# Reordering VectorE's queue in a two-layer kernel with a gated state-space scan

## Chip, cores, metric

The kernel runs on one Trainium2 chip, on all eight NeuronCores, with one launch and no exchange between the cores. Each core works on two of the sixteen sequences. The metric is the device time of the slowest core in microseconds (us); the time of a kernel is the median over runs.

## What is computed

Two residual layers stand one behind the other on x (16 sequences of 128 tokens, width 128, float32). The first is a graph attention of four rounds; its scores are chosen by edge type. The second, in which the change lies, is a gated state-space layer:

```python
xr, gate = jnp.split(x @ W_in.T, 2, axis=-1)
xc = silu(causal_conv(xr + t_emb, W_conv) + b_conv)
xn = layernorm(xc) * ln_g + ln_b
Bm, Cm, dt = jnp.split(xn @ W_xproj.T, 3, axis=-1)
dt = jnp.tanh(dt @ W_dt.T + b_dt) * 0.01
Ad = 1.0 + dt * -jnp.tanh(A_log)
Bd = Bm * jnp.minimum(norm(xn), 1.0)
def step(h, inputs):
    ad, bd, xt, ct = inputs
    h = jnp.clip(h * ad[:, :, None] + bd[:, :, None] * xt[:, None, :], -10.0, 10.0)
    return h, jnp.einsum('bd,bdh->bh', ct, h)
y = scan(step) + D * xn
x = x + (y * silu(gate)) @ W_out.T
```

The state has 16 numbers for each of 256 channels, and it is clipped at every one of the 128 steps.

## The kernel before

**Engines and queues.** The program is written out by hand: each of the five engines has its own list of instructions (blocks `tensor`, `vector`, `scalar`, `gpsimd`, `sync`), carried out in that order, and semaphores hold an instruction until its inputs are there. A wait holds everything behind it on the same engine. There is no planner; the order of the lists is the schedule.

**The first layer** takes some 55 us: eight slots (four rounds by two sequences) of matmuls on TensorE, the maximum over edge types on VectorE, exponentials and copies on ScalarE. Then come, for each sequence b (0 and 1), the convolution, the norm, the projections and the decay products, which give the tiles XN, BT, CT, TRI (`tri` scaled by the capped norm) and Y3.

**The scans.** 16 states by 256 channels make 4,096 recurrences for a sequence, laid out as 128 partitions by 32 groups. Four groups make a *unit*, so a sequence has eight units, and units 0 to 7 are sequence 0, units 8 to 15 sequence 1. Dividing by the running product of the decays turns each recurrence into a clipped running sum. For each unit u there are these steps, each on its own engine:

1. E: the outer product of XN and BT, 128 x 512. Units 5 to 7 and 12 to 15 (`ACT_RUNS`) get it from ScalarE, one state's column of all units of the run at a time, 16 instructions for a sequence (`outer_states`, instruction at L1063). Units 0, 8, 9, 10 get it from VectorE (`outer_dve`), the rest from GpSimd (`outer_pool`); both through the helper whose instruction is at L280. `e_engine` says which.
2. TensorE's `upper(u)` multiplies E by TRI (prefix sums, 4 matmuls, which the profile shows as 8 rows) into one of four PSUM banks and adds the upper bound (Y3 by BITS). It waits for E and for the scan of unit u-4, which frees the bank.
3. ScalarE's `upper(u)` copies the bank to HI (the upper limits).
4. TensorE's `lower(u)`, issued behind `upper(u+1)`, adds the lower bound to the bank.
5. VectorE's `scan(u)` (L986) runs the clipped running sum over bank and HI into V, one of six buffers.
6. GpSimd's `weigh(u)` (L285) multiplies V by the output weights CR, back into HI. VectorE does it for unit 15 (`weighted`).
7. TensorE's `collect(u)` sums HI over the states into the output y of its half: units 0 to 3 make half 0 of sequence 0, 4 to 7 half 1, and so on.

Between these, TensorE runs `side[u]` behind unit u: the second sequence's preparation in pieces, the collections, and three parts that the change is about. `skip_part(b)` (XD by the identity) waits for XD from GpSimd, MT from VectorE (`causal(b)`: the product of the causal part, from PSUM, by TRI) and CR from ScalarE; `add_linear(b)` follows with MT by XQ. `rows_of_bc(1)` (L609, L610) turns B and C of sequence 1 and waits for `first_states(1)` on VectorE (three small instructions). `project_out(b, c)` multiplies Z, VectorE's gated half (`gate(b, c)`), by the output matrix; `result(b)` adds the residual and lets the output go.

`stay_warm(n, bank)` issues n matmuls of zeros (tile `idle`, 128 x 512, bf16), whose result nobody reads; `WARM` lists the six places. The last one stands between `turn_products(0)` and `first_factors(0)`, just ahead of unit 0. `first_factors(0)` waits for two small rows (FIRST) from ScalarE.

VectorE's list in the stretch of the change, before:

```python
scan(3); all_parts(1); outer_dve(8); scan(4); outer_dve(9); scan(5); first_states(1)
scan(6); outer_dve(10); scan(7); scan(8); causal(1); gate(0, 0)
scan(9) ... scan(12); gate(0, 1); scan(13); scan(14); scan(15)
weighted(15); result(0); gate(1, 0); gate(1, 1); result(1)
```

ScalarE's list, before, with `E x n` for `outer_states(0, ..., n)`:

```python
E x 2; upper(0); turned(1); E x 2; upper(1); keep_rows(0); E x 2; step_size(1)
upper(2); keep_weights(0); squares(1); first_decays(1); E x 3; upper(3); E x 3
first_part(1); upper(4); E x 4; second_part(1); running_sums(1); first_inputs(1); upper(5)
```

Of the kernel before, what the change touches and what calls it, by code (L numbers as in the profile page):

```python
# [48 lines left out]
MAGIC = 1597463007.0  # L49
ROOT_STEPS = 3  # L50
NV = 6
WARM = (8, 3, 2, 2, 2, 2)
ACT_RUNS = ((5, 8), (12, 16))
NBANKS = 4
STRIP = 32
# [30 lines left out]
def build_program(nc, xT, adj, w128, mask, rows, ind, bits, small, w16, out):  # L86
    with ExitStack() as ctx:
# [162 lines left out]
        def e_engine(u):  # L250

            if any(lo <= u < hi for lo, hi in ACT_RUNS):
                return "act"
            return "dve" if u in (0, 8, 9, 10) else "pool"

        E_ORDER = {k: [u for u in range(UNITS) if e_engine(u) == k] for k in ("act", "pool", "dve")}

# [46 lines left out]
        def _(pe):  # L304
# [268 lines left out]
            def collects(a, b):  # L573

                for u in range(a, b):
                    collect(u)
# [49 lines left out]
            def project_out(b, c):  # L626

                pe.wait_ge(s["z_ready"], OC * b + c + 1)
                x = mm(bank[4 + b][:, S:2 * S], w("wout", c * D, (c + 1) * D), Z[:, b, c * S:(c + 1) * S], c == 0, c == OC - 1)
                if c == OC - 1:  # L630
                    x.then_inc(s["out_product"], 1)
# [32 lines left out]
                    3: lambda: (turn_decay(1), first_inputs_everywhere(1)), 4: lambda: turn_products(1), 5: lambda: (skip_part(0), add_linear(0)),  # L664
                    6: lambda: first_factors(1), 7: lambda: (rows_of_bc(1), collects(0, 3)),
                    8: lambda: (weights_everywhere(1), linear_part(1), collect(3)), 9: lambda: (skip_part(1), add_linear(1)),
                    11: lambda: collects(4, 8), 13: lambda: [project_out(0, c) for c in range(OC)], 15: lambda: collects(8, 12)}
            for u in range(UNITS):
                upper(u)
                if u >= 1:  # L670
# [10 lines left out]
        def _(v):  # L681
# [273 lines left out]
            def outer_dve(u):  # L955
                v.wait_ge(s["bt_ready"], u // UPB + 1)
                v.wait_ge(s["xn_ready"], u // UPB + 1)
                if u == 0:
                    for first in (0, GU // 2):
                        outer(nc.vector, 0, first, GU // 2).then_inc(s["e_dve_ready"], 1)  # L960
                else:
                    outer(nc.vector, u).then_inc(s["e_dve_ready"], 1)

            def causal(b):
                v.wait_ge(s["mt_product"], b + 1)
                v.wait_ge(s["tri_ready"], b + 1)
                tt(MT[:, b, :], bank[4 + b][:, 256:256 + S], TRI[:, b, :], ALU.mult).then_inc(s["mt_ready"], 1)
# [11 lines left out]
            def scan(u):  # L979

                v.wait_ge(s["lo_product"], u + 1)
                if u >= NV:
                    v.wait_ge(s["q_ready"], u - NV + 1)
                if u % UPB == 0:
                    v.wait_ge(s["start_ready"], u // UPB + 1)
                nc.vector.tensor_tensor_scan(V[:, u % NV, :], scan_bank(u), HI[:, u, :], 0.0, ALU.max, ALU.min).then_inc(s["v_ready"], 1)  # L986
# [47 lines left out]
            causal(0)  # L1034
            scan(3)
            all_parts(1)
            outer_dve(8)
            scan(4)
            outer_dve(9)
            scan(5)  # L1040
            first_states(1)
            scan(6)
            outer_dve(10)
            scan(7)
            scan(8)
            causal(1)
            gate(0, 0)
            for u in range(UPB + 1, UNITS):
                scan(u)
                if u == UPB + 4:  # L1050
                    gate(0, 1)
            v.wait_ge(s["v_ready"], UNITS)
            v.wait_ge(s["cr_ready"], B)
            weighted(nc.vector, UNITS - 1).then_inc(s["q_last_ready"], 1)
            result(0)
            gate(B - 1, 0)
            gate(B - 1, 1)
            result(B - 1)

# [1 line left out]
        def _(act):  # L1061
# [96 lines left out]
            def keep_weights(b):  # L1158
                act.wait_ge(s["cr_product"], b + 1)
                a_(CR[:, b, :], bank[6 + b][:, 256:256 + S], ACT.Copy).then_inc(s["cr_ready"], 1)  # L1160
# [38 lines left out]
            first_inputs(0)  # L1199
            gate_tanh(1)  # L1200
            second_part(0)
            outer_states(0, 0, 2)
            upper(0)
            turned(1)
            outer_states(0, 2, 2)
            upper(1)
            keep_rows(0)
            outer_states(0, 4, 2)
            step_size(1)
            upper(2)  # L1210
            keep_weights(0)
            squares(1)
            first_decays(1)
            outer_states(0, 6, 3)
            upper(3)
            outer_states(0, 9, 3)
            first_part(1)
            upper(4)
            outer_states(0, 12, 4)
            second_part(1)  # L1220
            running_sums(1)
            first_inputs(1)
# [17 lines left out]
        @block.gpsimd  # L1240
        def _(pool):
            tt, ts = nc.gpsimd.tensor_tensor, nc.gpsimd.tensor_scalar
            for i, x in enumerate((1.0, 1.0, -1.0, -0.5, 0.5)):
                x = nc.gpsimd.memset(consts[:, i:i + 1], x)
            x.then_inc(s["consts_ready"], 1)
            nc.gpsimd.memset(zero[:], 0.0).then_inc(s["zeroed"], 1)
            nc.gpsimd.memset(X1[:, :, 0:PAD], 0.0).then_inc(s["x1_padded"], 1)
            nc.gpsimd.memset(Y3[:], 0.0).then_inc(s["y3_blank"], 1)
            pool.wait_ge(s["bits_loaded"], 16)
            nc.gpsimd.tensor_copy(IDENT[:], ident_bf).then_inc(s["ident_ready"], 1)  # L1250
            pool.wait_ge(s["w6_loaded"], 16)
            nc.gpsimd.tensor_copy(REPEYE[:].rearrange("p (n c) -> p n c", c=CG), w("sel", 0, CG).rearrange("p (o c) -> p o c", o=1).broadcast_to((P, NST, CG))
                                  ).then_inc(s["repeye_ready"], 1)
            pool.wait_ge(s["alog_tanh"], 1)
            ts(nA[:, 1, :], nA[:, 0, :], -0.01, None, ALU.mult).then_inc(s["na_ready"], 1)  # L1255
            pool.wait_ge(s["small_loaded"], 16)
            tt(TE[:], cond_rows, conv_rows.rearrange("p (o c) -> p o c", o=1).broadcast_to((TAPS + 1, B, DI)), ALU.mult).then_inc(s["te_ready"], 1)
            pool.wait_ge(s["rows_loaded"], 16)
            pool.wait_ge(s["w6_loaded"], 16)
            for k in range(TAPS):  # L1260
                tt(WIN4[:, k, :], w("winx"), row("conv", k * DI, (k + 1) * DI), ALU.mult).then_inc(s["win4_ready"], 1)
            def reorder(b, c):

                pool.wait_ge(s["xn_ready"], b + 1)
                nc.gpsimd.tensor_copy(XQ[:, b, c * P:(c + 1) * P].rearrange("p (g j q) -> p j g q", j=GU, q=CG),
                                      XN[:, b, c * P:(c + 1) * P].rearrange("p (j g q) -> p j g q", j=GU, q=CG)).then_inc(s["xq_ready"], 1)

            def skip(b):

                pool.wait_ge(s["xq_ready"], OC * (b + 1))  # L1270
                tt(XD[:, b, :], XQ[:, b, :], row("dskip"), ALU.mult).then_inc(s["xd_ready"], 1)

            def norm_root(b):

                pool.wait_ge(s["variance_ready"], b + 1)
                tt(root[:, 0, b:b + 1], root_of[:, 0, b:b + 1], consts[:, 3:4], ALU.pow).then_inc(s["norm_root"], 1)  # L1276

            def cap_root(b):

                pool.wait_ge(s["squares_summed"], b + 1)  # L1280
                ts(root_of[:, 1, b:b + 1], ssq[:, b:b + 1], 1.0, None, ALU.min).then_inc(s["square_capped"], 1)
                pool.wait_ge(s["square_capped"], b + 1)
                tt(root[:, 1, b:b + 1], root_of[:, 1, b:b + 1], consts[:, 4:5], ALU.pow).then_inc(s["cap_root"], 1)

            pool.wait_ge(s["consts_ready"], 1)
            norm_root(0)
            cap_root(0)
            def outer_pool(u):

                pool.wait_ge(s["bt_ready"], u // UPB + 1)  # L1290
                pool.wait_ge(s["xn_ready"], u // UPB + 1)
                outer(nc.gpsimd, u).then_inc(s["e_pool_ready"], 1)

            def weigh(u):

                pool.wait_ge(s["cr_ready"], u // UPB + 1)
                pool.wait_ge(s["v_ready"], u + 1)
                weighted(nc.gpsimd, u).then_inc(s["q_ready"], 1)

            pool.wait_ge(s["rest_ready"], 1)  # L1300
            outer_pool(1)
            outer_pool(2)
            norm_root(1)
            outer_pool(3)
            outer_pool(4)
            for c in range(OC):
                reorder(0, c)
            skip(0)
            weigh(0)
            cap_root(1)  # L1310
            weigh(1)
            weigh(2)
            weigh(3)
            outer_pool(11)
            weigh(4)
            reorder(1, 0)
            weigh(5)
            reorder(1, 1)
            weigh(6)
            skip(1)  # L1320
            for u in range(7, UNITS - 1):
                weigh(u)
# [98 lines left out]
```

## Time and profile before

| what | value |
|---|---|
| median of 3 runs | 109.36 us (108.2 to 110.13) |
| profiled execution | 109.03 us, span 107.2 us (core 1, the slowest) |
| spans of the eight cores | 102.8 to 107.2 us |
| mean granted TensorE clock of the cores | 0.919 (core 1) to 0.990 (core 7) |
| busy: TensorE / VectorE / ScalarE / GpSimd | 92.7 / 66.5 / 40.3 / 35.8 us |
| chain that ended last, by engine | TensorE 69%, VectorE 10%, DMA 8%, issue 5% |

The profile is of one execution, on the slowest of its cores; times in its rows are counted from that core's first instruction. What a run takes beside the span lies ahead of the first and behind the last instruction. "Busy" for TensorE counts pipelined matmuls from issue to end, so 86% of the span is not 86% of its peak. An idle time in brackets is that of the engine before the row, with the instruction that ended it; a releaser called "issue" means that the profile shows no wait. The granted clock 1.00 is 2.4 GHz, 0.50 is 1.2 GHz.

### The profile page before, as it was taken

To read this page: it belongs to the slowest core of one execution; us is meant where nothing else is said; L and a number is where in the kernel's file an instruction comes from. 1 tells how busy PE (TensorE), PEld (TensorE's weight loads), DVE (VectorE), ACT (ScalarE), POOL (GpSimd) and SP (SyncE) were. 2 spreads that over 40 slices of the span, in tenths; PEclk is the share of its full clock that TensorE was granted. 3 is DMA by queue.
4 is the path that set the end of the run, shared out by engine and by line. 5 is a ranking of instruction groups with operands and counts; after the bars stand their busy time and mean duration, and the time that the engine had idled before them with its cause. 6 is when DMAs were issued, how large, how long until landed. Compare 5 with 4: busy or idle time off the path is not lost.

```text
span 107.2 us, 1987 instructions; the slowest of 8 cores (102.8 to 107.2 us)
## 1 busy us (share of the span) xinstructions
PE 92.7 (86%) x727; PEld 72.3 (67%) x727; DVE 66.5 (62%) x187; ACT 40.3 (38%) x124; POOL 35.8 (33%) x52
## 2 busy tenths in 40 slices
PE   6971799989999999999999899994999959959751
PEld 2540696957888887977777689882966657838420
DVE  5410512666877976875657693969997555584951
ACT  5030001042252443233324636899555746322200
POOL 3000101000039100000002179596699940863800
PEclk9995555599999999999999967999999999999999
DMA  3999880000000000000000000000000000000000
GB/s 46 179 237 225 295 326 9 0 0 6 3 0 0 0 6 3 0 0 0 6 0 0 0 0 0 0 0 3 6 0 3 0 0 6 0 0 0 6 24 24
DMA packets 1948, 3.79 MB, mean 35 GB/s; under 512 B 241, under 2 KB 1154, under 8 KB 1938
## 3 DMA queue, kind: packets, MB, share of 16 engines
q1 hardware_dynamic: 1440, 3.21, 10.8%
q10 hardware_dynamic: 498, 0.44, 2.1%
q8 instruction: 6, 0.10, 0.4%
q14 instruction: 4, 0.03, 0.1%
HBM read 3.52 MB, written 0.13 MB: 34 GB/s over the span
## 4 chain that ended last, share of the span: by engine, by line
PE 69%; DVE 10%; DMA 8%; issue 5%; ACT 3%; POOL 2%; ACTq 0%; DVEq 0%; POOLq 0%
PE banks L306 67%; DMA ADJ<-adj 8%; DVE V L986 2%; DVE ES L766 1%; POOL HI L285 1%; ACT E L1063 1%; DVE Z L689 1%; PE banks L405 1%; ACT L1063 1%; DVE NM L686 1%; ACT HI L1063 1%; POOL root L1276 1%; DVE OUT L683 1%; DVE ia L901 0%; DVE XN L689 0%
## 5 line engine op out<-in xcount | busy, mean ns | idle before, releaser
L986 DVE TENSOR_TENSOR_SCAN V<-banks,HI 128x512 f32<-128x512 f32 x16 | 19.4, 1215 | 9.9 <-PE banks L306 9.4
L285 POOL TENSOR_TENSOR HI<-V,CR 128x512 f32<-128x512 f32 x15 | 19.6, 1306 | 10.4 <-DVE V L986 9.0
L306 PE MATMUL banks<-TRI,E 128*128 128x128 f32 x128 | 18.9, 295 | 1.5 <-ACT E L1063 1.5
L306 PEld LDWEIGHTS banks<-TRI,E 128*128 128x128 f32 x128 | 17.0, 205 | 2.6 <-issue 2.1
L1063 ACT ACTIVATE HI<-banks 128x508 f32<-128x508 f32 x16 | 9.5, 593 | 15.1 <-PE banks L306 14.9
L1063 ACT ACTIVATE E<-XN,BT 128x96 f32<-128x96 f32 (+1 forms) x32 | 10.1, 376 | 0.0
L306 PE MATMUL banks<-Y,BITS 128*128 128x512 bf16 x32 | 9.9, 387 | 0.0
L306 PE MATMUL banks<-XC,W 128*128 128x128 f32 x44 | 9.6, 301 | 0.0
L766 DVE TENSOR_REDUCE ES<-banks 128x128 f32<-128x512 f32 x8 | 5.5, 691 | 6.4 <-PE banks L306 6.4
L306 PE MATMUL banks<-idle 128*128 128x512 bf16 x19 | 7.8, 545 | 1.0 <-DVE idle L691 1.0
L1276 POOL TENSOR_TENSOR root<-root_of,consts 128x1 f32<-128x1 f32 x2 | 1.1, 561 | 21.0 <-DVE root_of L686 21.0
L306 PEld LDWEIGHTS banks<-XC,W 128*128 128x128 f32 x44 | 7.1, 204 | 0.1
L280 POOL TENSOR_TENSOR E<-XN,BT 128x512 f32<-128x512 f32 x5 | 5.7, 1164 | 2.9 <-DVE banks L689 2.9
L1063 ACT ACTIVATE PT<-banks 128x128 f32<-128x128 f32 x8 | 2.2, 277 | 11.6 <-PE banks L405 11.6
L306 PE MATMUL banks<-HI,W 128*32 128x128 f32 x128 | 4.9, 278 | 0.8 <-POOL HI L285 0.8
L306 PE MATMUL banks<-XT,W 128*128 128x128 f32 (+1 forms) x22 | 5.3, 327 | 0.0
L1063 ACT ACTIVATE VT<-banks,pvb,pv 128x128 f32<-128x128 f32 x8 | 3.6, 453 | 4.0 <-PE banks L306 4.0
L1255 POOL TENSOR_SCALAR nA<-nA 128x16 f32<-128x16 f32 x1 | 0.3, 288 | 13.9 <-ACT nA L1063 13.9
L306 PEld LDWEIGHTS banks<-HI,W 128*32 128x32 f32 x128 | 3.1, 109 | 2.6 <-POOL HI L285 1.3
L689 DVE SCALAR_TENSOR_TENSOR PP<-banks,W,PL 128x128 f32<-128x128 f32 x8 | 2.8, 349 | 3.0 <-PE banks L306 2.9
L306 PEld LDWEIGHTS banks<-idle 128*128 128x128 bf16 x19 | 2.2, 137 | 3.5 <-issue 2.3
L1063 ACT ACTIVATE EX<-EL,nmax 128x128 f32<-128x128 f32 x8 | 3.2, 401 | 3.2 <-DVE nmax L775 3.2
(178 smaller groups left out, 184.3 us busy)
## 6 DMA issues: line engine op xcount, KB each, us to landing
ROWS<-rows SPq DMA_DIRECT2D x1, 912.0 KB, 10.6
W<-w SPq DMA_DIRECT2D x2, 384.0 KB, 7.0
W<-w SPq DMA_DIRECT2D x1, 512.0 KB, 11.0
W<-w SPq DMA_DIRECT2D x1, 320.0 KB, 10.2
W<-w SPq DMA_DIRECT2D x1, 288.0 KB, 9.9
XT<-xT ACTq DMA_DIRECT2D x1, 128.0 KB, 5.8
ADJ<-adj ACTq DMA_DIRECT2D x1, 128.0 KB, 8.6
W<-w SPq DMA_DIRECT2D x1, 128.0 KB, 8.8
```

The costliest lines, as they stand in the source:

```text
L280: return e.tensor_tensor(E[:, u, first * P:(first + groups) * P].rearrange("p (g n c) -> p g n c", n=NST, c=CG), x4, b4, ALU.mult)
L285: return e.tensor_tensor(HI[:, u, :].rearrange("p (g t) -> p g t", g=GU), V[:, u % NV, :].rearrange("p (g t) -> p g t", g=GU), CR[:, u // ...
L306: return nc.tensor.matmul(o, a, b, start=start, stop=stop, **k)
L405: nc.tensor.transpose(bank[U_BANK[n % B]][:, TP], PR[:, n, :], ident).then_inc(s["p_turned"], 1)
L683: return nc.vector.tensor_tensor(o, a, b, op)
L686: return nc.vector.tensor_scalar(o, a, s1, s2, op0) if op1 is None else nc.vector.tensor_scalar(o, a, s1, s2, op0, op1)
L689: return nc.vector.scalar_tensor_tensor(out=o, in0=a, scalar=sc, in1=b, op0=op0, op1=op1)
L766: nc.vector.tensor_reduce(ES[:, n, :], banks[:, 0:TYPES, cols(n % B)].rearrange("p k j -> p j k"), AX.X, ALU.max).then_inc(s["es_ready"], 1)
L986: nc.vector.tensor_tensor_scan(V[:, u % NV, :], scan_bank(u), HI[:, u, :], 0.0, ALU.max, ALU.min).then_inc(s["v_ready"], 1)
L1063: return nc.scalar.activation(o, i, f, bias=bias, scale=scale, **k)
L1255: ts(nA[:, 1, :], nA[:, 0, :], -0.01, None, ALU.mult).then_inc(s["na_ready"], 1)
L1276: tt(root[:, 0, b:b + 1], root_of[:, 0, b:b + 1], consts[:, 3:4], ALU.pow).then_inc(s["norm_root"], 1)
```

## The change

Five edits, all of order or place; no instruction is added but two zero matmuls, and none is left out.

- `WARM`'s last number is 4, not 2.
- E of unit 8 is made by GpSimd, between the weighings of units 2 and 3, no longer by VectorE.
- VectorE's list: `outer_dve(9)` stands behind `scan(6)`, `causal(1)` and `outer_dve(10)` behind `scan(7)` and ahead of `scan(8)`; `gate(0, 1)` follows `scan(11)`; `result(0)` and `gate(1, 0)` follow `scan(14)`.
- ScalarE's 16 columns of E for units 5 to 7 are spread 4, 3, 2, 3, 4, all ahead of the copy of unit 4.
- TensorE collects units 8 to 10 behind unit 14, and only unit 11 behind unit 15.

```diff
@@ -49,7 +49,7 @@
 MAGIC = 1597463007.0
 ROOT_STEPS = 3
 NV = 6
-WARM = (8, 3, 2, 2, 2, 2)
+WARM = (8, 3, 2, 2, 2, 4)
 ACT_RUNS = ((5, 8), (12, 16))
 NBANKS = 4
 STRIP = 32
@@ -251,7 +251,7 @@
 
             if any(lo <= u < hi for lo, hi in ACT_RUNS):
                 return "act"
-            return "dve" if u in (0, 8, 9, 10) else "pool"
+            return "dve" if u in (0, 9, 10) else "pool"
 
         E_ORDER = {k: [u for u in range(UNITS) if e_engine(u) == k] for k in ("act", "pool", "dve")}
 
@@ -664,7 +664,7 @@
                     3: lambda: (turn_decay(1), first_inputs_everywhere(1)), 4: lambda: turn_products(1), 5: lambda: (skip_part(0), add_linear(0)),
                     6: lambda: first_factors(1), 7: lambda: (rows_of_bc(1), collects(0, 3)),
                     8: lambda: (weights_everywhere(1), linear_part(1), collect(3)), 9: lambda: (skip_part(1), add_linear(1)),
-                    11: lambda: collects(4, 8), 13: lambda: [project_out(0, c) for c in range(OC)], 15: lambda: collects(8, 12)}
+                    11: lambda: collects(4, 8), 13: lambda: [project_out(0, c) for c in range(OC)], 14: lambda: collects(8, 11), 15: lambda: collect(11)}
             for u in range(UNITS):
                 upper(u)
                 if u >= 1:
@@ -1034,26 +1034,26 @@
             causal(0)
             scan(3)
             all_parts(1)
-            outer_dve(8)
             scan(4)
-            outer_dve(9)
             scan(5)
             first_states(1)
             scan(6)
+            outer_dve(9)
+            scan(7)
+            causal(1)
             outer_dve(10)
-            scan(7)
             scan(8)
-            causal(1)
             gate(0, 0)
             for u in range(UPB + 1, UNITS):
                 scan(u)
-                if u == UPB + 4:
+                if u == UPB + 3:
                     gate(0, 1)
+                if u == UNITS - 2:
+                    result(0)
+                    gate(B - 1, 0)
             v.wait_ge(s["v_ready"], UNITS)
             v.wait_ge(s["cr_ready"], B)
             weighted(nc.vector, UNITS - 1).then_inc(s["q_last_ready"], 1)
-            result(0)
-            gate(B - 1, 0)
             gate(B - 1, 1)
             result(B - 1)
 
@@ -1199,24 +1199,23 @@
             first_inputs(0)
             gate_tanh(1)
             second_part(0)
-            outer_states(0, 0, 2)
+            outer_states(0, 0, 4)
             upper(0)
             turned(1)
-            outer_states(0, 2, 2)
+            outer_states(0, 4, 3)
             upper(1)
             keep_rows(0)
-            outer_states(0, 4, 2)
+            outer_states(0, 7, 2)
             step_size(1)
             upper(2)
             keep_weights(0)
+            outer_states(0, 9, 3)
             squares(1)
             first_decays(1)
-            outer_states(0, 6, 3)
             upper(3)
-            outer_states(0, 9, 3)
+            outer_states(0, 12, 4)
             first_part(1)
             upper(4)
-            outer_states(0, 12, 4)
             second_part(1)
             running_sums(1)
             first_inputs(1)
@@ -1310,6 +1309,7 @@
             cap_root(1)
             weigh(1)
             weigh(2)
+            outer_pool(8)
             weigh(3)
             outer_pool(11)
             weigh(4)
```

## Rows read from the trace of the kernel before

**Rows 1.** TensorE's timeline, core 1: start, us, instruction, [idle before <-releaser]

```profile
74.38 1.13 PE L306 MATMUL banks<-TRI,E 128*128 128x128 f32 x8 [1.45 <-ACT E L1063]
...
75.78 0.61 PE L306 MATMUL banks<-IDENT,XD 128*128 128x128 f32 x4
...
76.67 1.06 PE L306 MATMUL banks<-TRI,E 128*128 128x128 f32 x8
...
80.31 0.27 PE L609 MATMUL banks<-IDENT,BT 128*16 128x128 f32 x1
...
87.06 0.68 PE L306 MATMUL banks<-IDENT,XD 128*128 128x128 f32 x4 [1.54 <-issue]
...
96.19 0.49 PE L306 MATMUL banks<-Z,W 128*128 128x128 f32 x2 [1.28 <-DVE Z L689]
...
99.25 1.08 PE L306 MATMUL banks<-HI,W 128*32 128x128 f32 x32
...
103.51 0.42 PE L306 MATMUL banks<-HI,W 128*32 128x128 f32 x8
```

**Rows 2.** ScalarE's timeline, core 1: last columns of E, sequence 0

```profile
73.08 1.16 ACT L1063 ACTIVATE E<-XN,BT 128x96 f32<-128x96 f32 x4
```

**Rows 3.** VectorE's timeline on core 1, 56 to 108 us

```profile
61.93 0.26 DVE L689 SCALAR_TENSOR_TENSOR banks<-p,W,inv 48x128 f32<-48x128 bf16 x1
...
73.44 0.92 DVE L689 SCALAR_TENSOR_TENSOR banks<-p,W,inv 48x128 f32<-48x128 bf16 x1
74.27 0.27 DVE L683 TENSOR_TENSOR MT<-banks,TRI 128x128 f32<-128x128 f32 x1
...
75.84 0.68 DVE L280 TENSOR_TENSOR E<-XN,BT 128x512 f32<-128x512 f32 x1
...
79.89 0.28 DVE L689 SCALAR_TENSOR_TENSOR HI<-banks,UCUT 128x32 f32<-128x32 f32 x1
...
86.69 0.27 DVE L683 TENSOR_TENSOR MT<-banks,TRI 128x128 f32<-128x128 f32 x1
...
95.87 0.27 DVE L689 SCALAR_TENSOR_TENSOR Z<-banks,GATE 128x128 f32<-128x128 f32 x1
98.04 3.88 DVE L986 TENSOR_TENSOR_SCAN V<-banks,HI 128x512 f32<-128x512 f32 x3 [1.91 <-PE banks L306]
101.95 0.69 DVE L285 TENSOR_TENSOR HI<-V,CR 128x512 f32<-128x512 f32 x1
...
102.76 0.28 DVE L689 SCALAR_TENSOR_TENSOR Z<-banks,GATE 128x128 f32<-128x128 f32 x1
```

**Rows 4.** The page's costliest groups: busy, mean ns, then idle before

```profile
L1063 ACT ACTIVATE HI<-banks 128x508 f32<-128x508 f32 x16 | 9.5, 593 | 15.1 <-PE banks L306 14.9
```

**Rows 5.** GpSimd's timeline on core 1: the weighings of units 2 and 3

```profile
72.93 1.27 POOL L285 TENSOR_TENSOR HI<-V,CR 128x512 f32<-128x512 f32 x1 [0.17 <-DVE V L986]
75.82 1.83 POOL L285 TENSOR_TENSOR HI<-V,CR 128x512 f32<-128x512 f32 x1 [1.62 <-DVE V L986]
```

**Rows 6.** TensorE's timeline on core 1, 54 to 75 us

```profile
60.78 0.60 PE L306 MATMUL banks<-idle 128*128 128x512 bf16 x2
61.60 0.60 PE L306 MATMUL banks<-consts,FIRST 1*128 1x2 f32 x4 [0.22 <-ACT FIRST L1063]
...
67.12 1.06 PE L306 MATMUL banks<-TRI,E 128*128 128x128 f32 x8
```

**Rows 7.** Windows of cores 1, 7 and 1; PEclk stands third from last

```profile
57.00:75.00 18.00, 16.20 (x102) 13.30 (x102) 13.46 (x40) 12.49 (x42) 11.19 (x15) 0.91 0.00 0
...
57.00:75.00 18.00, 16.03 (x117) 13.12 (x116) 15.14 (x41) 13.34 (x44) 12.96 (x16) 1.00 0.01 1
...
7.50:21.70 14.20, 11.15 (x52) 9.02 (x51) 4.41 (x26) 0.49 (x2) 0.58 (x2) 0.52 0.56 171
```

**Rows 8.** TensorE's timeline on core 7, 58 to 74 us

```profile
60.39 0.60 PE L306 MATMUL banks<-consts,FIRST 1*128 1x2 f32 x4 [0.22 <-ACT FIRST L1063]
...
64.61 1.06 PE L306 MATMUL banks<-TRI,E 128*128 128x128 f32 x8
```

## Prediction

> **What bounds the kernel now.** Read the chain that ended last first: most of it is TensorE's. That says which engine to follow, not what there is to gain. So the next view is TensorE's own timeline through the sixteen units, and there the reader looks for brackets, for a row with idle time before it. Between 72 and 100 us three are over a microsecond: 1.45 us before unit 5's prefix products, ended by ScalarE's E; 1.54 us before the second XD products, put down to "issue"; 1.28 us before the second product of Z, ended by VectorE [rows 1]. For each, the timeline of the engine that ends it says what it did instead. ScalarE wrote its last four columns of E from 73.08 to 74.24, behind unit 4's copy [rows 2]. "Issue" is VectorE in truth: MT of sequence 1 ends at 86.96, and the XD products start at 87.06; MT stood behind the scan of unit 8 [rows 1, 3]. Half 1 of sequence 0's Z ends at 96.14, behind the scan of unit 12 [rows 3]. The three waits sum to 4.27 us. At the very end there is a fourth: the collection of unit 15 starts at 103.51, though VectorE's weighing, its input, ended at 102.64; it stands behind a product of a Z that was made from 102.76 on [rows 1, 3].
>
> **The change, part by part.** Times are those of the profiled core; I follow the wait that ends last from place to place.
>
> *ScalarE's outer products.* Sixteen columns of E serve units 5 to 7. The last four now stand ahead of unit 4's copy, not behind it; a column takes 0.29 us (1.16 for four [rows 2]). The columns pulled ahead of the first copies go where ScalarE sits idle: 15.1 us in all before its sixteen copies, nearly all of it for TensorE [rows 4]. At unit 4 the cover is thinnest: four columns stand there instead of three, so the copy may be 0.29 us late, which TensorE notices only behind unit 5's prefix products, a microsecond on. Without cover the price would be 0.29 us a column, 1.16 at most. So unit 5 starts at 74.38 - 1.45 = 72.95 or so. What is late next: 1.40 us behind its start come the XD products of sequence 0 (74.38 and 75.78 now [rows 1]), so at 74.35, and they wait for sequence 0's MT, which VectorE ends at 74.54 [rows 3], its order up to there being unchanged. XD and MT products took 0.89 us (75.78 to 76.67), so unit 6 starts near 75.5 instead of 76.67. Of 1.45 us, 1.2 is kept.
>
> *Unit 8's product to GpSimd, unit 9's later.* TensorE cannot turn B and C of sequence 1 (80.31 [rows 1]) before VectorE's first states, which end at 80.17 [rows 3]. VectorE worked from 75.84 to there, two outer products among it, each some 0.6 us of its queue (0.68 with its tail [rows 3]). Both leave that stretch: 80.17 - 1.2 = 78.97. TensorE, 1.2 us early, arrives at 79.1. So the 1.2 us passes through; without this part it would be lost here. On GpSimd the new product lies in a hole: GpSimd idles 1.62 us before the weighing of unit 3 [rows 5]. What this product takes there no row shows; the nearest rows are operations of the same size, 1.27 us alone and 1.83 beside VectorE [rows 5]. I take 1.27, as VectorE has no outer product left there. Unit 8 asks for it near 80.2, over 4 us later, so both ends cost TensorE nothing. Behind it on GpSimd stand the weighings; their readers, the collections, come behind the turn at 79.1.
>
> *MT of sequence 1 ahead of unit 10's product and unit 8's scan.* TensorE is free for the XD products at 87.06 - 1.54 = 85.52 now, so at 84.3 after the shift. VectorE's scan of unit 7 ends near 83.05 then, and MT (0.27 [rows 3]) at 83.3. The wait is gone: 84.35 instead of 87.06, together 2.7 us. Late next is XD itself, from GpSimd, or the product for unit 10, needed at 85.3.
>
> Here the two engines collide. The VectorE operation at 73.44 has two operands in SBUF and took 0.92 us while a weighing ran, its twin at 61.93 took 0.26; and the weighing of unit 3 took 1.83 beside VectorE's outer product against 1.27 for the one before it [rows 3, 5]. The products of units 9 and 10 now meet a busy GpSimd and may wait 0 to 1.27 us each. I take 0.66, the measured case. Unit 9's wait lies ahead of the scan of unit 7, which cannot start before 81.8, so it is hidden; unit 10's delays the scan of unit 8, and TensorE asks for that scan four units later.
>
> By the Trainium skill's GPSIMD Engine Reference (section Key points) GpSimd shares its SBUF interfaces with VectorE and contends with instructions that have two SBUF inputs. The scans, which read one operand from PSUM, are spared by that rule, and their rows agree (1.29 us each from 98.04 on); both moved products are exposed to it, and at the worst it adds what rival 2 prices.
>
> *Z of sequence 0 one scan earlier.* Its second product starts at 96.19 now. The scan of unit 11 moves with TensorE by 2.7 us. Z was made at 95.87, behind two scans, so behind one of them (1.24 us less) it would be made at 95.87 - 1.24 - 2.7 = 91.93, and the product starts at 92.2: 4.0 us early in all.
>
> *The tail.* Collections 8 to 10 now stand ahead of unit 15: thirty-two matmuls took 1.08 us [rows 1], so twenty-four take 0.8, and they delay unit 15 and the scan of unit 14: 3.2 us early remain. That scan, the second of three at 1.29 us from 98.04, ends at 100.6 now, so at 97.4. The result and Z, some 0.45 us of VectorE's time, then come ahead of the last scan: 97.85 to 99.1; the weighing (0.69 [rows 3]) ends at 99.8. The collection of unit 15 follows at once, at 99.8 instead of 103.51: 3.7 us. Behind it the order is unchanged. So the early result and Z cost 0.45 us in front of the last scan and win the 0.87 between 102.64 and 103.51.
>
> *Two more zero matmuls, and the clock.* From 60.78 on two such matmuls took 0.60 us, then TensorE idled 0.22 us for ScalarE's first rows [rows 6]. Two more take 0.2 to 0.3 each; 0.22 is covered, so they cost 0 to 0.4 us; I take 0.1. What they may give back: on core 1 the mean granted clock from 57 to 75 us was 0.91, on core 7 it was 1.00 [rows 7] (four of the eight cores show the one, four the other). A share of 0.09 of 18 us, at half the clock, is 3.2 us at 1.2 GHz instead of 2.4. The price is read by comparing the two cores: from the first-factor products to unit 2's, core 1 took 67.12 - 61.60 = 5.52 us, core 7 64.61 - 60.39 = 4.22 [rows 6, 8]. That is 1.30 us, and the slowest core paid it. Ahead of the fall TensorE ran tiny products with waits between them, and the added matmuls stand in just that place. Whether they suffice no row shows: the gain is 0 or 1.3. I take 1.3, since half of the cores passed the place at full clock even with two.
>
> **Sum.** The profiled execution took 109.03 us, of which 107.2 are the span. 109.03 - 3.7 + 0.1 - 1.3 = 104.1. It lay 0.3 under the median of 109.36, so against that I forecast 104.4.
>
> **Rivals.**
> 1. *The clock falls all the same*, and the added matmuls do nothing. For: nothing in the trace shows how much work would hold it. Against: four matmuls instead of two just ahead of the fall. 104.4 + 1.3 = 105.7.
> 2. *GpSimd is late with XD.* For: the collisions. If both VectorE products wait the full 1.27 us, 0.6 more than taken, and stretch GpSimd's operations by 0.56 (1.83 - 1.27), the XD products start some 0.85 us later: 105.3; with rival 1, 106.6. Against: GpSimd's hole of 1.62 us.
> 3. *The scans take the place of the waits.* Sixteen scans stand in one queue with their copies, and only unit 8's shift of 1.2 us might survive: 109.36 - 1.2 = 108.2. Against: VectorE still idles 1.91 us before unit 13's scan [rows 3].
> 4. *Slower: TensorE stays at 1.2 GHz for long.* The place is the first units, where the XD products get a new wait of 0.2 us or more. The price is 1.30 us for 3.2, or 0.41 us for each microsecond at that clock. Early in the program core 1 ran 14.2 us at 0.52 [rows 7]; such a stretch would cost 5.8: 109.36 - 3.7 + 5.8 - 1.3 = 110.2. It decides from 12.3 us on, (3.7 + 1.3) / 0.41. Against: in the units the waits get shorter, not longer.
>
> **How the numbers follow.** Forecast 0.57, its own range 103.4 to 105.2 (the zero matmuls' 0 to 0.4, 1.45 kept at unit 5 instead of 1.2, half a microsecond for the tail). Rival 1: 0.25. Rival 2: 0.11, half of it with rival 1. Rival 3: 0.04. Rival 4: 0.03. The range from 103.0 to 106.4 leaves out rivals 3 and 4, half of rival 2 and some of the forecast's edges. A measurement of this kernel can tell about 2% from no change, here 107.2 us. Faster than that are the forecast and rivals 1 and 2: 0.93. Within 2% lie rival 3 and most of rival 4: 0.05. Slower by over 2%, a longer stretch than rival 4's: 0.02.
>
> **What would show it.** In the changed profile: no idle time for ScalarE's E before unit 5, but 0.2 to 0.8 us for VectorE's MT before the first XD products; no idle time over half a microsecond before the second ones; Z's wait at its second product under 0.3 us; the collection of unit 15 released by VectorE's weighing; the granted clock at 2.4 GHz from 57 to 75 us on all cores. The prediction is wrong if the XD products wait for GpSimd by over a microsecond, or if the scans follow one another without gaps from unit 4 on.

## The result and the profile after

The changed kernel takes 103.62 us (median; 103.09 to 103.86), the kernel before 108.88 us in the runs beside it: a ratio of 0.953, 95% interval 0.945 to 0.961. A second look, beside other runs of the kernel before, gave 103.68 us and 0.959 (0.955 to 0.964). The forecast was 104.4, with a range from 103.0 to 106.4.

The profiled execution took 103.73 us, its slowest core (core 1) 101.9. First TensorE's timeline of that core, where the three waits stood; columns are start, us, engine, line, instruction, and in brackets the idle time before it.

```profile
59.88 1.04 PE L306 MATMUL banks<-idle 128*128 128x512 bf16 x4
60.84 0.60 PE L306 MATMUL banks<-consts,FIRST 1*128 1x2 f32 x4
...
65.06 1.06 PE L306 MATMUL banks<-TRI,E 128*128 128x128 f32 x8
...
70.80 1.16 PE L306 MATMUL banks<-TRI,E 128*128 128x128 f32 x8
...
72.58 0.68 PE L306 MATMUL banks<-IDENT,XD 128*128 128x128 f32 x4 [0.20 <-issue]
...
73.55 1.06 PE L306 MATMUL banks<-TRI,E 128*128 128x128 f32 x8
...
77.19 0.27 PE L609 MATMUL banks<-IDENT,BT 128*16 128x128 f32 x1
...
82.23 0.61 PE L306 MATMUL banks<-IDENT,XD 128*128 128x128 f32 x4
...
89.63 0.82 PE L306 MATMUL banks<-Z,W 128*128 128x128 f32 x4
90.29 1.06 PE L306 MATMUL banks<-TRI,E 128*128 128x128 f32 x8
...
96.81 0.43 PE L306 MATMUL banks<-HI,W 128*32 128x128 f32 x8 [1.29 <-POOL HI L285]
...
97.69 0.66 PE L306 MATMUL banks<-HI,W 128*32 128x128 f32 x8
98.75 0.79 PE L306 MATMUL banks<-Z,W 128*128 128x128 f32 x2 [0.41 <-DVE Z L689]
```

Set beside [rows 1], the brackets are what the reader is to look for. Unit 5 (70.80) has none, where it had 1.45; the XD products of sequence 0 behind it (72.58) have a new one of 0.20. The second XD products (82.23) lost their 1.54, and the four matmuls of Z (89.63) run as one row, where 1.28 us lay between two and two. To compare places, count from unit 2's prefix products (67.12 before [rows 6], 65.06 here), from which both kernels run at the full clock until the last matmuls: unit 5 started 7.26 us after it and now 5.74, unit 6 9.55 and 8.49, the turn of B and C 13.19 and 12.13, the second XD products 19.94 and 17.17. So 1.52, 1.06, 1.06 and 2.77 us are won at these places.

VectorE's timeline shows where its pieces went:

```profile
72.21 0.28 DVE L683 TENSOR_TENSOR MT<-banks,TRI 128x128 f32<-128x128 f32 x1
...
73.78 2.52 DVE L986 TENSOR_TENSOR_SCAN V<-banks,HI 128x512 f32<-128x512 f32 x2
...
76.77 0.28 DVE L689 SCALAR_TENSOR_TENSOR HI<-banks,UCUT 128x32 f32<-128x32 f32 x1
...
78.27 1.03 DVE L280 TENSOR_TENSOR E<-XN,BT 128x512 f32<-128x512 f32 x1
...
81.06 0.27 DVE L683 TENSOR_TENSOR MT<-banks,TRI 128x128 f32<-128x128 f32 x1
81.25 0.68 DVE L280 TENSOR_TENSOR E<-XN,BT 128x512 f32<-128x512 f32 x1
...
89.64 0.27 DVE L689 SCALAR_TENSOR_TENSOR Z<-banks,GATE 128x128 f32<-128x128 f32 x1
...
94.13 1.22 DVE L986 TENSOR_TENSOR_SCAN V<-banks,HI 128x512 f32<-128x512 f32 x1 [1.09 <-PE banks L306]
95.27 0.26 DVE L683 TENSOR_TENSOR OUT<-banks,X 128x128 f32<-128x128 f32 x1
95.45 0.28 DVE L689 SCALAR_TENSOR_TENSOR Z<-banks,GATE 128x128 f32<-128x128 f32 x1
95.65 1.21 DVE L986 TENSOR_TENSOR_SCAN V<-banks,HI 128x512 f32<-128x512 f32 x1
96.89 0.69 DVE L285 TENSOR_TENSOR HI<-V,CR 128x512 f32<-128x512 f32 x1
...
99.59 0.29 DVE L683 TENSOR_TENSOR OUT<-banks,X 128x128 f32<-128x128 f32 x1 [0.89 <-PE banks L306]
```

MT of sequence 0 ends at 72.49, just ahead of the XD products (72.58) that now wait for it. The scans of units 4 and 5 follow one another (73.78, two in one row) with no outer product between them. The first states end at 77.05, and TensorE's turn starts at 77.19. MT of sequence 1 ends at 81.33, 0.9 us before it is asked for. Z of sequence 0 (89.64) stands behind one scan, and the result and Z of sequence 1 (95.27, 95.45) ahead of the last one. The scan of unit 14 (94.13) waits 1.09 us for TensorE.

GpSimd's timeline, same core:

```profile
72.10 1.11 POOL L280 TENSOR_TENSOR E<-XN,BT 128x512 f32<-128x512 f32 x1
73.76 1.27 POOL L285 TENSOR_TENSOR HI<-V,CR 128x512 f32<-128x512 f32 x1 [0.55 <-DVE V L986]
...
80.64 0.73 POOL L1270 TENSOR_TENSOR XD<-XQ,ROWS 128x256 f32<-128x256 f32 x1
81.32 1.73 POOL L285 TENSOR_TENSOR HI<-V,CR 128x512 f32<-128x512 f32 x1
...
95.49 1.26 POOL L285 TENSOR_TENSOR HI<-V,CR 128x512 f32<-128x512 f32 x1 [1.05 <-DVE V L986]
```

Unit 8's product lies in the hole before the weighing of unit 3, which still waits 0.55 us for VectorE, and that weighing takes 1.27 instead of 1.83 [rows 5]. XD is done at 81.37. The last row is the weighing of unit 14; it ends at 96.75, and the collection of unit 14 on TensorE (96.81) had waited 1.29 us for it.

The clock, in windows (the third number from the end is the granted clock): core 1 from 55 to 75 us, then the same core at the end.

```profile
55.00:75.00 20.00, 19.48 (x136) 15.37 (x134) 16.46 (x45) 14.48 (x48) 14.28 (x19) 1.00 0.01 1
...
95.00:97.00 2.00, 0.71 (x24) 0.41 (x21) 1.97 (x5) 0.00 (x0) 1.26 (x1) 1.00 0.15 41
97.00:99.90 2.90, 2.13 (x20) 1.00 (x12) 1.17 (x3) 0.00 (x0) 0.00 (x0) 0.57 0.00 0
```

From 55 to 75 us it is 1.00, on all eight cores, where four of them had 0.91 [rows 7]. But it falls at the end: 0.57 is the mean from 97.0 on, 1.00 up to 97.4 and 0.50 behind it. The last collection takes 0.66 us and the last product 0.79; they took 0.42 [rows 1] and 0.49 before.

**Where the 5.3 us went**, from 109.03 to 103.73, between the profiled executions:

| stretch of the slowest core | before | after | change |
|---|---|---|---|
| start of the span to the first-factor products | 61.60 | 60.84 | -0.76 |
| first-factor products to unit 2's prefix products | 5.52 | 4.22 | -1.30 |
| unit 2's prefix products to the last result | 37.76 | 34.53 | -3.23 |
| outside these | 4.15 | 4.14 | 0.0 |

Each stretch runs from the start of a row to the start of a row. The last result is VectorE's last row, 99.59 after and, before:

```profile
104.88 0.29 DVE L683 TENSOR_TENSOR OUT<-banks,X 128x128 f32<-128x128 f32 x1 [0.58 <-PE banks L306]
```

The first line is chance for the most part, since the lists ahead of it are the same but for the zero matmuls: the first-factor products start between 58.2 and 61.6 us on the cores of the kernel before and between 59.2 and 61.0 on those of the changed one, and the two added matmuls lengthen it by 0.14 us (from 0.82 to 0.96 between the first zero matmul and the first-factor products).

The second and the third line carry the experiments, since they hardly scatter. On a core at full clock the second is 4.22 in every profile, and the third is 37.76 in the kernel before and 33.95 in the changed one, on every core whose clock lasts to the end. Below, "unit 2 to the last result" is this third line.

### The profile page after: what moved, and what is told of

Read it like the earlier page. It is cut to its first block, busy times and chain, and to the rows that moved or that the text cites. A ratio compares the mean times of both kernels' runs of the same rounds, so it can differ in the third digit from the quotient of the medians.

```text
span 101.9 us, 1991 instructions; the slowest of 8 cores (99.8 to 101.9 us)
## 1 busy us (share of the span) xinstructions
PE 91.8 (90%) x729; PEld 70.4 (69%) x729; DVE 66.0 (65%) x186; ACT 39.9 (39%) x124; POOL 36.5 (36%) x53
## 4 chain that ended last, share of the span: by engine, by line
PE 72%; DVE 10%; DMA 8%; issue 3%; POOLq 1%; ACT 1%; POOL 1%; ACTq 0%; DVEq 0%
PE banks L306 70%; DMA ADJ<-adj 8%; DVE ES L766 1%; POOLq L87 1%; DVE NM L686 1%; DVE V L986 1%; ACT L1063 1%; PE banks L405 1%; POOL root L1275 1%; DVE PP L689 0%; DVE ia L901 0%; DVE XN L689 0%; DVE st L854 0%; DVE XS L689 0%; DVE R L686 0%
## 5 line engine op out<-in xcount | busy, mean ns | idle before, releaser
L306 PE MATMUL banks<-TRI,E 128*128 128x128 f32 x128 | 17.8, 282 | 0.0
L306 PEld LDWEIGHTS banks<-TRI,E 128*128 128x128 f32 x128 | 15.7, 191 | 1.2 <-issue 0.8
L280 POOL TENSOR_TENSOR E<-XN,BT 128x512 f32<-128x512 f32 x6 | 6.4, 1075 | 2.8 <-DVE banks L689 2.8
L306 PE MATMUL banks<-HI,W 128*32 128x128 f32 x128 | 5.4, 287 | 1.3 <-POOL HI L285 1.3
```

What stands on the lines that cost most here:

```text
L280: return e.tensor_tensor(E[:, u, first * P:(first + groups) * P].rearrange("p (g n c) -> p g n c", n=NST, c=CG), x4, b4, ALU.mult)
L306: return nc.tensor.matmul(o, a, b, start=start, stop=stop, **k)
```

## The experiments

Ten variants of one of the two kernels, and the changed kernel once more. What all of them gave (the third line on cores whose clock lasts to the end; ratios against the kernel before in the same runs). The runs are from several chips, on which the kernel before took 108.39 to 109.11 us, so between rows the ratio says more than the time:

| variant | unit 2 to the last result, us | time, us | ratio, 95% interval |
|---|---|---|---|
| changed, two zero matmuls | 33.97 | 104.83 | 0.968 (0.963 to 0.973) |
| before, four zero matmuls | 37.76 | 107.41 | 0.991 (0.987 to 0.995) |
| before, ScalarE's list alone | 37.73 | 108.45 | 0.997 (0.993 to 1.002) |
| changed, MT of sequence 1 late | 35.73 | 105.82 | 0.971 (0.967 to 0.976) |
| changed, unit 8 on VectorE | 34.37 | 104.42 | 0.958 (0.953 to 0.963) |
| changed, Z of sequence 0 late | 35.27 | 106.09 | 0.975 (0.970 to 0.980) |
| changed, early result and Z undone | 34.48 | 104.48 | 0.968 (0.959 to 0.978) |
| changed, collections 8 to 11 late | 32.96 | 102.81 | 0.949 (0.944 to 0.953) |
| changed, zero matmuls in the tail | 33.94 | 103.03 | 0.954 (0.949 to 0.959) |
| changed, tail packed | 32.78 | 102.23 | 0.944 (0.939 to 0.950) |
| changed, again | 33.94 | 103.68 | 0.959 (0.955 to 0.964) |

### The clock: two zero matmuls or four

```diff
-WARM = (8, 3, 2, 2, 2, 4)
+WARM = (8, 3, 2, 2, 2, 2)
```

> The changed kernel with two zero matmuls ahead of unit 0 instead of four. Theory (the two added ones hold the clock): from 55 to 75 us the mean granted clock is 0.9 again on some of the cores, each of these takes 1.3 us more from the first-factor products to unit 2's (5.5 instead of 4.2), and the time is 0.4 to 1.3 us above the changed kernel's 103.6. Rival (the new order holds it, or the fall was chance): 1.00 on all cores, 103.6.

Windows of cores 0 and 1, 55 to 75 us, of the changed kernel with two:

```profile
55.00:75.00 20.00, 19.45 (x130) 15.92 (x129) 15.64 (x40) 14.12 (x45) 15.05 (x18) 0.91 0.00 1
...
55.00:75.00 20.00, 19.25 (x135) 15.48 (x135) 16.52 (x43) 14.84 (x49) 14.54 (x18) 1.00 0.00 1
```

Three of the eight cores (0, 5, 7) show 0.91 again and take 5.49 to 5.52 us over the second line; the other five show 1.00 and 4.22. The time is 1.2 us higher, by the ratios 0.9 to 1.6. The same edit the other way round, on the kernel before:

> The kernel before with four zero matmuls ahead of unit 0 instead of two, nothing else. Theory: 1.00 on all eight cores from 57 to 75 us, 4.2 us from the first-factor products to unit 2's on each of them, and a time 0.5 to 1.3 us under the kernel before. Rival (no effect, cost 0 to 0.4 us): equal or slower by up to 0.4 us.

All eight cores show 1.00 and 4.22 us, and the time fell by 1.0 us, 0.9% (0.5% to 1.3%). So the two added matmuls hold the clock in either order of the lists, and the new order alone does not. In three profiles with two of them 10 of 24 cores fell (four, three, and three in the variant with ScalarE's list alone); in the ten profiles with four none of 80 did. Whether it is the work of the two that counts, or the wait of 0.22 us that they cover, no run separates.

### ScalarE's list alone

The kernel before with the 16 columns of E spread as 4, 3, 2, 3, 4 ahead of unit 4's copy:

```diff
-outer_states(0, 0, 2); upper(0); turned(1); outer_states(0, 2, 2)
+outer_states(0, 0, 4); upper(0); turned(1); outer_states(0, 4, 3)
...
-upper(4); outer_states(0, 12, 4)
+outer_states(0, 12, 4); first_part(1); upper(4)
```

> The kernel before with ScalarE's new list alone. Theory (VectorE's outer products for units 8 and 9 are late next, as the prediction has it): unit 5 starts 1.45 us earlier and unit 6 by 1.1, but the turn of B and C of sequence 1 waits for VectorE's first states and starts where it did; the time is that of the kernel before, within 0.3 us. Rival (the 1.1 us passes through by itself): 1.1 us less.

TensorE's timeline on core 0, its slowest:

```profile
72.28 1.16 PE L306 MATMUL banks<-TRI,E 128*128 128x128 f32 x8
...
79.69 0.27 PE L609 MATMUL banks<-IDENT,BT 128*16 128x128 f32 x1 [1.10 <-DVE HI L689]
...
86.44 0.68 PE L306 MATMUL banks<-IDENT,XD 128*128 128x128 f32 x4 [1.55 <-issue]
```

Unit 5 no longer waits for E, but the turn of B and C now waits 1.10 us for VectorE's first states (before: 0.10). The third line is 37.73, the gain zero: the whole 1.1 us came back as another wait, as the prediction had it.

### Unit 8's product back on VectorE

```diff
-            return "dve" if u in (0, 9, 10) else "pool"
+            return "dve" if u in (0, 8, 9, 10) else "pool"
...
+            outer_dve(8)
             scan(4)
...
-            outer_pool(8)
```

> The changed kernel with unit 8's outer product back on VectorE, ahead of the scan of unit 4. Theory: VectorE's first states come 0.6 to 1.1 us later (the product's 0.6, and up to 0.5 where it meets a weighing), the turn of B and C waits that long, and the time rises by 0.6 to 1.1 us. Rival (GpSimd's queue was the tighter one, and it has 1.1 us less to do): no rise or a gain.

TensorE's timeline on core 6, then VectorE's and GpSimd's:

```profile
78.65 0.27 PE L609 MATMUL banks<-IDENT,BT 128*16 128x128 f32 x1 [0.51 <-DVE HI L689]
```

```profile
74.83 0.67 DVE L280 TENSOR_TENSOR E<-XN,BT 128x512 f32<-128x512 f32 x1
75.44 2.32 DVE L986 TENSOR_TENSOR_SCAN V<-banks,HI 128x512 f32<-128x512 f32 x2
```

```profile
74.81 1.83 POOL L285 TENSOR_TENSOR HI<-V,CR 128x512 f32<-128x512 f32 x1 [1.62 <-DVE V L986]
```

The turn waits 0.51 us for VectorE's first states, and the third line is 0.42 us more: the direction of the theory, but under its range. VectorE's product ran at once (0.67 us), and it was GpSimd that paid for the collision: the weighing beside it took 1.83. The two scans behind it take 2.32 us in one row, where they took 2.52 in the changed kernel; the likely reading is that the product covers 0.2 us of waits. With the run above this splits the step: with both products left in VectorE's stretch all of the 1.1 us is lost, with unit 9's alone moved some 0.6 of it is kept.

### MT of sequence 1, and Z of sequence 0, each put back

```diff
             scan(7)
-            causal(1)
             outer_dve(10)
             scan(8)
+            causal(1)
```

> The changed kernel with MT of sequence 1 back behind the scan of unit 8 (unit 10's product ahead of that scan, as in the change). Theory: the second XD products wait 1.6 us for VectorE, nothing behind makes that good, and the time rises by 1.6 us to some 105.2. Rival (the scans, the weighings or the tail hold the end anyway): under 0.5 us more.

```diff
-                if u == UPB + 3:
+                if u == UPB + 4:
                     gate(0, 1)
```

> The changed kernel with the second Z of sequence 0 back behind the scan of unit 12. Theory: the second product of Z waits 1.3 us again and all behind it is 1.3 us later: 104.9. Rival (VectorE idles 0.8 and 1.1 us ahead of the scans of units 13 and 14, which takes it up): under 0.5 us more.

TensorE's timeline of each (core 4 of the first, core 2 of the second):

```profile
84.51 0.68 PE L306 MATMUL banks<-IDENT,XD 128*128 128x128 f32 x4 [1.54 <-issue]
```

```profile
92.62 0.49 PE L306 MATMUL banks<-Z,W 128*128 128x128 f32 x2 [1.28 <-DVE Z L689]
```

Each wait is back at its old length, 1.54 and 1.28 us, and what it costs from unit 2 to the last result is 1.78 and 1.32 us. Nothing behind takes either up. The times lie 2.2 and 2.5 us above the changed kernel's, but on another chip. Beside unit 8 on VectorE, which ran on the same chip, they are 1.40 and 1.67 us longer, where the third lines differ by 1.36 and 0.90. So the first is accounted for; a part of the second's rest lies ahead of the units, where runs differ (on its slowest core the first-factor products started at 62.2 us, against 60.8 in the changed kernel), and what else adds to it stays open.

### The early result and Z undone

```diff
-                if u == UNITS - 2:
-                    result(0)
-                    gate(B - 1, 0)
...
             weighted(nc.vector, UNITS - 1).then_inc(s["q_last_ready"], 1)
+            result(0)
+            gate(B - 1, 0)
```

> The changed kernel with the result of sequence 0 and the first Z of sequence 1 back behind VectorE's last weighing. Theory (they win 0.85 us at the last collection and cost 0.45 ahead of the last scan): 0.4 us more from unit 2 to the last result, 34.4 instead of 33.95, and 104.0 against the changed kernel's 103.6. Rival (the last collection waits for the weighing of unit 14 anyway): 0 or a gain of 0.4 us.

34.48 against 33.95: standing ahead of the last scan, these two instructions win 0.53 us. The 34.48 is that of one core, the only one of the eight whose clock lasted to the end. The time is 0.8 us above the changed kernel's on the same chip (104.48 and 103.68), but the intervals of the ratios overlap.

### Collections 8 to 11 put back behind unit 15

```diff
-14: lambda: collects(8, 11), 15: lambda: collect(11)}
+15: lambda: collects(8, 12)}
```

> The changed kernel with collections 8 to 11 all behind unit 15, as before. Theory (the move only delays unit 15): unit 15 starts 0.8 us earlier, the scan of unit 14 too, VectorE's early Z finds its collection done, and the time falls by 0.8 us to 102.8. Rival (the move is needed so that the early Z doesn't hold the last scan): VectorE waits for the collection of unit 11 ahead of Z, and the time is 103.6 or more.

32.96, so 1.0 us less: this edit of the change costs time. TensorE's timeline of this variant on core 2 shows why, and below it VectorE's scans of units 13 and 14:

```profile
91.79 1.05 PE L306 MATMUL banks<-TRI,E 128*128 128x128 f32 x8
...
93.21 1.08 PE L306 MATMUL banks<-HI,W 128*32 128x128 f32 x32
...
96.00 0.43 PE L306 MATMUL banks<-HI,W 128*32 128x128 f32 x8 [0.82 <-POOL HI L285]
```

```profile
91.99 2.54 DVE L986 TENSOR_TENSOR_SCAN V<-banks,HI 128x512 f32<-128x512 f32 x2 [0.76 <-PE banks L306]
```

Unit 15 starts at 91.79, and the four collections (93.21) fill the time in which VectorE scans unit 14; Z comes in time all the same. In the changed kernel three of them stand ahead of unit 15, and with it the lower bound of unit 14 that VectorE's scan waits for comes late: that scan waited 1.09 us there, and here it follows that of unit 13 in one row.

### The clock at the end

```diff
-            collects(12, UNITS - 1)
+            collects(12, UNITS - 2)
+            pe.wait_ge(s["v_ready"], UNITS - 3)
+            stay_warm(4, 2)
+            collect(UNITS - 2)
```

> The changed kernel with four zero matmuls (0.9 us) where TensorE waits 1.29 us for the weighing of unit 14. Theory (the clock falls in that wait, and the last collection, 0.66 instead of 0.42 us, and the last product, 0.79 instead of 0.49, pay for it): the last matmuls take 0.42 and 0.49 again, 0.5 us less in all: 103.1. Rival (the fall comes of what ran earlier, or comes all the same): no gain, and up to 0.4 us lost where the zero matmuls themselves run at half clock.

Core 1, TensorE's timeline:

```profile
94.42 1.04 PE L306 MATMUL banks<-idle 128*128 128x512 bf16 x4
95.77 0.43 PE L306 MATMUL banks<-HI,W 128*32 128x128 f32 x8 [0.32 <-POOL HI L285]
...
96.60 0.43 PE L306 MATMUL banks<-HI,W 128*32 128x128 f32 x8
97.44 0.49 PE L306 MATMUL banks<-Z,W 128*128 128x128 f32 x2 [0.41 <-DVE Z L692]
```

The zero matmuls take the wait for GpSimd's weighing from 1.29 us to 0.32 and push nothing back; the last collection and product take 0.43 and 0.49 on all eight cores, and all eight have 33.94. In the two profiles of the changed kernel 9 of 16 cores had 34.15 to 34.59. The worst of these lost 0.65 us there. On the whole time 0.6 us show, 103.03 against 103.6, but the ratios, 0.954 against 0.953 and 0.959, do not part the two.

That the wait brings the fall is not shown by this. The variants with MT of sequence 1 late and with Z of sequence 0 late have the same wait and no zero matmuls in it, and all their sixteen cores ran the last product in 0.49 us. Core 4 of the first:

```profile
99.16 0.43 PE L306 MATMUL banks<-HI,W 128*32 128x128 f32 x8 [1.29 <-POOL HI L285]
...
100.83 0.49 PE L306 MATMUL banks<-Z,W 128*128 128x128 f32 x2 [0.41 <-DVE Z L689]
```

So the zero matmuls went with a clock that lasted, but so did edits far ahead of the tail. What sets the fall off stays open.

### The tail packed

The collections put back, the result of sequence 0 behind the scan of unit 12, and the first product of sequence 1's Z ahead of the collection of unit 14:

```diff
-14: lambda: collects(8, 11), 15: lambda: collect(11)}
+15: lambda: collects(8, 12)}
...
-            collects(12, UNITS - 1)
-            project_out(B - 1, 0)
+            collects(12, UNITS - 2)
+            project_out(B - 1, 0)
+            collect(UNITS - 2)
...
+                if u == UNITS - 4:
+                    result(0)
                 if u == UNITS - 2:
-                    result(0)
                     gate(B - 1, 0)
```

> Three moves on the changed kernel: collections 8 to 11 all behind unit 15; the result of sequence 0 behind the scan of unit 12, where VectorE idles 0.76 us; the first product of sequence 1's Z ahead of the collection of unit 14, where TensorE waits. Theory: the first gives 1.0 us as it did alone, the other two take 0.2 us off the last scan and off the last collection: 32.75 us from unit 2 to the last result, some 102.5. Rival (the weighing of unit 14 on GpSimd holds the last collection): 32.95, as with the first alone.

> The changed kernel once more, for a comparison on the chip of the two others. Both theories: 0.953 of the kernel before, 33.95 us from unit 2 to the last result on cores whose clock lasts to the end and up to 0.55 us more on the others, 4.2 us from the first-factor products to unit 2's on all cores.

32.78 on all eight cores, and 102.23 us against 103.68 on the same chip: 1.4% under the changed kernel, and 5.6% (5.0% to 6.1%) under the one before. TensorE's timeline of core 0:

```profile
96.58 0.49 PE L306 MATMUL banks<-Z,W 128*128 128x128 f32 x2
97.46 0.43 PE L306 MATMUL banks<-HI,W 128*32 128x128 f32 x8 [0.40 <-POOL HI L285]
98.11 0.43 PE L306 MATMUL banks<-HI,W 128*32 128x128 f32 x8 [0.22 <-DVE HI L285]
98.95 0.49 PE L306 MATMUL banks<-Z,W 128*128 128x128 f32 x2 [0.41 <-DVE Z L690]
```

The last collection (98.11) now waits 0.22 us for VectorE's own weighing and for nothing else, so GpSimd's weighing no longer holds it.

## Why the prediction was right, and where not

**ScalarE's list.** Right. Unit 5 came 1.52 us early (1.45 said), unit 6 1.06 (1.2 said). The new wait for MT of sequence 0 is there, 0.20 us, at the low end of the 0.2 to 0.8 said.

**Unit 8 and 9.** Right: the turn came 1.06 us early, the 1.06 of unit 6 passed through, and with neither product moved the gain was zero. GpSimd's product took 1.11 us where 1.27 was taken from a weighing.

**MT of sequence 1.** Right: 2.77 us at the second XD products against 2.7; putting it back cost 1.78. XD, feared late, was 0.86 us early. Rival 2 did not come. The collisions did: unit 9's product took 1.03 us beside a weighing instead of 0.68, and unit 10's went first and stretched a weighing to 1.73, while the scans, with one operand in PSUM, kept 1.22 us. By the Trainium skill's GPSIMD Engine Reference (section Key points) GpSimd contends with VectorE instructions that have two SBUF inputs; the trace agrees. But both delays were hidden: behind the two products VectorE still idled 0.62 and 0.51 us for TensorE.

**Z of sequence 0.** Right: unit 14 starts 4.16 us early (96.51 - 67.12 = 29.39 in the trace of before, 25.23 now), of which 1.39 here; 1.28 said.

**The tail.** The step that failed in size is the sentence "Behind it the order is unchanged", by which what follows the last collection costs what it did. Up to that collection the sum held: it starts 3.76 us early (36.39 and 32.63 us after unit 2), 3.7 said. But the last result is only 3.23 us early, because TensorE's clock fell to 1.2 GHz at 97.4 us, and the last collection and product took 0.54 us more. The slowest core of before had not paid that, some of its others had (0.79 to 0.80 for the last product on cores 0, 3 and 5). Between cores whose clock lasts the gain is 3.8 us (37.76 and 33.95). The path into the last collection is also not the forecast one alone. The forecast leaves out GpSimd's weighing of unit 14 and the collection behind it, and the profile's chain that ended last runs through these, not through VectorE's weighing. The two paths lie close: on core 7, whose clock lasted, VectorE's weighing ends at 97.47 and the last collection starts at 97.53. Inside the tail, the three collections ahead of unit 15 cost 1.0 us where 0.8 was said.

**The zero matmuls.** Right: they cost 0.14 us (0.1 said), and the stretch that the fall had lengthened by 1.3 us on the cores it reached is 4.22 us on all. The time of the kernel before fell by 1.0 us with them alone. The chance of 0.25 for rival 1 was given to an open question, which the two variants have closed for this kernel. The reason offered, "tiny products with waits between them", says more than the rows do: they show one wait, of 0.22 us [rows 6].

**The sum.** 3.7 + 1.3 - 0.1 = 4.9 us were forecast. The two stretches and the zero matmuls gave 3.23 + 1.30 - 0.14 = 4.39; the remaining 0.9 of the 5.3 us between the profiled executions came from an earlier start, which by the scatter of the cores belongs to the run and not to the change. Between the medians it was 5.26 us and in the second look 5.0, so part of how near 103.62 lies to the forecast is luck: the missing half microsecond of the tail and the earlier start offset each other.

## What to carry to other kernels

A wait that is taken away is worth what the next one leaves of it: name that one, with its time, before counting the gain. ScalarE's 1.45 us was worth nothing until VectorE's two outer products were moved, and 1.06 then. Where each engine carries out its list in order, look for the short instruction that another engine waits for and that stands behind a long one whose turn could be later; and look the other way too, since three collections moved a place forward, though nothing waited for them there, cost 1.0 us. Measure such edits between two instructions of one core rather than by the time of the whole: here that distance repeats to 0.05 us on cores whose clock lasts, and the time scatters by one or two.

## What was not expected of the hardware

TensorE's clock fell where the profile shows it busy: from 57 to 62 us TensorE of core 1 in the kernel before was busy 4.66 of 5.00 us, with no idle time over 0.22 us in its rows around the zero matmuls [rows 6], and still 10 of 24 cores went to 1.2 GHz for over 3 us between 58 and 66 us. With two more zero matmuls (1.04 us for four, 0.60 for two) none of 80 cores did. At the end of the program the fall cost up to 0.65 us on 9 of the changed kernel's 16 cores. It did not come on eight cores with four zero matmuls in the wait of 1.29 us. But it did not come either on the sixteen cores of two variants that have that wait and no zero matmuls in it, so these runs don't show what brings it on.
